# Free bytes between the tiles of a conditional-MoE kernel: other residues modulo 256

## The diff under test

Five tiles that nothing uses are added between the others: in order 32, 192, 32, 192 and 64 bytes of each partition.

```diff
+        sb("x_offset", [P, 8])
         x_in = sb("x_in", [P, ITEMS * IC])
         x_hi, x_lo = sb("x_hi", [P, ITEMS * IC], F32R), sb("x_lo", [P, ITEMS * IC], F32R)
...
         a_hi, a_lo = sb("a_hi", [P, H], F32R), sb("a_lo", [P, H], F32R)
+        sb("mixed_b_offset", [P, 48])
         mixed_b_hi, mixed_b_lo = sb("mixed_b_hi", [P, 2 * H], F32R), sb("mixed_b_lo", [P, 2 * H], F32R)
         base = sb("base", [P, KH * H])
         w0 = sb("w0", [P, 2, KH * H])
         mixed_b = w0[:, 0, :]
+        sb("w0_offset", [P, 8])
         w0_hi, w0_lo = sb("w0_hi", [P, 2, KH * H], F32R), sb("w0_lo", [P, 2, KH * H], F32R)
         x1 = sb("x1", [P, 2 * ITEMS * IC])
...
         s_raw = sb("s_raw", [P, CW])
+        sb("s_offset", [P, 48])
         s_hi, s_lo = sb("s_hi", [P, CHUNKS, CW], F32R), sb("s_lo", [P, CHUNKS, CW], F32R)
+        sb("w_offset", [P, 16])
         w_raw = sb("w_raw", [P, RAW, QW])
         w_hi, w_lo = sb("w_hi", [P, SPLIT, QW], F32R), sb("w_lo", [P, SPLIT, QW], F32R)
```

## The program it belongs to

```python
def _L0_cond_ref(x, w, W_base, b_base, As, Bs):
    out = jnp.einsum('btc,oc->bto', x, W_base) + b_base
    h = jnp.einsum('btc,erc->bter', x, As)
    lora = jnp.einsum('bter,eor,be->bto', h, Bs, w)
    return out + lora * 2.0

def _gemma_mlp(x, gate_w, up_w, down_w):
    g = jnp.einsum('bsh,hi->bsi', x, gate_w)
    u = jnp.einsum('bsh,hi->bsi', x, up_w)
    return jnp.einsum('bsi,ih->bsh', jax.nn.gelu(g, approximate=True) * u, down_w)

# _L1_cond_ref: dense_w holds the two routing weights of each item, else zeros
    out = sum over e of dense_w[:, e] * _gemma_mlp(x, skill_gate[e], skill_up[e], skill_down[e])
    out = out + _gemma_mlp(x, shared_gate, shared_up, shared_down)

x = x + _L0_cond_ref(x, cond_8, ...)
x = x + _L1_cond_ref(x, cond_8, ...)
```

## Baseline

| | |
|---|---|
| profiled execution, its own time | 430.8 us |
| its span | 428.8 us |
| TensorE matmuls busy | 421.5 us (98%), 3082 matmuls |
| TensorE weight loads busy | 393.8 us (92%), overlapping the matmuls |
| VectorE, ScalarE busy | 282.5 us (66%), 230.1 us (54%) |
| chain that ended last | PE 97%, DVE 1%, DMA 1% |
| granted TensorE clock, mean | 0.998 of full speed |
| matmuls of 512 columns (shared weights) | 564 |
| matmuls of 256 columns, experts' weights | 2304 |
| matmuls of 256 columns, W0 and A | 96 and 48 |

### Its profile

How to read it: one execution, slowest core, us unless ns; L and a number is a source line. 1 busy time by engine, 2 the same in 40 slices (tenths; PEclk the granted TensorE clock), 3 DMA queues, 4 the chain that set the end, 5 groups by cost and what they waited for, 6 DMA issues and landing times.

```text
span 428.8 us, 7970 instructions
## 1 busy us (share of the span) xinstructions
PE 421.5 (98%) x3082; PEld 393.8 (92%) x3082; DVE 282.5 (66%) x369; ACT 230.1 (54%) x302; POOL 4.9 (1%) x9
## 2 busy tenths in 40 slices
PE   8899999999999999999999999999999999999996
PEld 6899999999999999999999999999999999999995
DVE  6899584886667476476567847568556666665643
ACT  5686474565556445465445745356545545555441
POOL 2100000000000000000000000000000000000000
PEclk9999999999999999999999999999999999999999
DMA  4874541383444443134544323424433543332001
GB/s 155 315 249 169 186 185 50 134 311 116 174 133 145 144 147 116 65 115 149 196 148 150 120 83 139 148 75 124 144 108 140 197 147 121 106 141 76 2 0 50
DMA packets 14082, 58.72 MB, mean 137 GB/s; under 512 B 1376, under 2 KB 3680, under 8 KB 14048
## 3 DMA queue, kind: packets, MB, share of 16 engines
q1 hardware_dynamic: 14048, 58.24, 39.1%
HBM read 56.14 MB, written 2.10 MB: 136 GB/s over the span
## 4 chain that ended last, share of the span: by engine, by line
PE 97%; DVE 1%; DMA 1%; issue 0%
PE gate_ps L527 10%; PE up_ps L527 10%; PE out_ps L527 10%; PE up_ps L528 10%; PE gate_ps L528 10%; PE gate_ps L529 10%; PE up_ps L529 10%; PE out_ps L529 10%; PE out_ps L528 10%; PE l_ps L527 1%; PE l_ps L528 1%; PE l_ps L529 1%; PE out_ps L651 1%; DMA small_in<-small 1%; DVE x L421 0%; DVE y L446 0%
## 5 line engine op out<-in xcount | busy, mean ns | idle before, releaser
L388 DVE TENSOR_TENSOR w_lo<-w_raw,w_hi 128x1536 fp32r<-128x1536 f32 x64 | 112.2, 1753 | 4.8 <-ACT w_hi L290 4.7
L297 ACT ACTIVATE gelu<-gate_ps 128x512 f32<-128x512 f32 x96 | 57.1, 595 | 97.7 <-PE gate_ps L529 97.7
L290 ACT ACTIVATE w_hi<-w_raw 128x1536 fp32r<-128x1536 f32 x64 | 94.9, 1483 | 0.1
L309 ACT ACTIVATE hid_hi<-hid 128x512 fp32r<-128x512 f32 x96 | 60.6, 632 | 62.3 <-DVE hid L457 43.2
L460 DVE SCALAR_TENSOR_TENSOR hid<-gelu,route_w,up_ps 128x512 f32<-128x512 f32 x64 | 47.7, 745 | 68.4 <-PE up_ps L529 43.7
L388 DVE TENSOR_TENSOR hid_lo<-hid,hid_hi 128x512 fp32r<-128x512 f32 x96 | 66.0, 687 | 19.0 <-ACT hid_hi L309 19.0
L527 PE MATMUL gate_ps<-x_hi,w_lo 128*128 128x256 f32 x256 | 71.0, 277 | 0.0
L527 PE MATMUL out_ps<-hid_hi,w_lo 128*128 128x256 f32 x256 | 70.9, 277 | 0.0
L528 PE MATMUL gate_ps<-x_lo,w_hi 128*128 128x256 f32 x256 | 70.9, 277 | 0.0
L529 PE MATMUL gate_ps<-x_hi,w_hi 128*128 128x256 f32 x256 | 70.9, 277 | 0.0
L528 PE MATMUL up_ps<-x_lo,w_hi 128*128 128x256 f32 x256 | 70.9, 277 | 0.0
(11 more groups left out here) (78 smaller groups left out, 623.9 us busy)
## 6 DMA issues: line engine op xcount, KB each, us to landing
w_raw<-experts SPq DMA_DIRECT2D x64, 768.0 KB, 4.4
s_raw<-shared SPq DMA_DIRECT2D x8, 384.0 KB, 3.3
x_in<-x SPq DMA_DIRECT2D x4, 512.0 KB, 5.0
outT<-y SPq DMA_DIRECT2D x8, 256.0 KB, 2.7
small_in<-small SPq DMA_DIRECT2D x1, 293.0 KB, 2.9
base<-base_wT SPq DMA_DIRECT2D x1, 256.0 KB, 4.4
```

The costliest lines, as they stand in the source:

```text
L290: nc.scalar.activation(w_hi[:, r % SPLIT, :], w_raw[:, r % RAW, :], ACT.Copy).then_inc(w_hi_done, 1)
L297: nc.scalar.activation(gelu[:, s % 2, :], gate_ps[s % 2][:], ACT.Gelu_apprx_tanh) \
L309: nc.scalar.activation(hid_hi[:, s % HB, :], hid[:, s % 2, :], ACT.Copy).then_inc(hid_hi_done, 1)
L388: return nc.vector.tensor_tensor(out, value, hi.bitcast(F32), ALU.subtract)
```

## Measured

The edit cost 1.3% of the run time.

The changed kernel takes 436.67 us (median of 4 runs, 436.39 to 437.10), the kernel before in the same comparison 430.73 us (430.52 to 431.33): an estimated ratio of 1.0132, 95% interval 1.0119 to 1.0146. It is slower by 5.94 us; 423.5 us had been forecast.

What follows compares the result with a forecast made beforehand. TensorE, busy 98% of the span, was taken as the bound. Shared matmuls' 7.2 us plus about 0.7 us for layer 0 and the low-rank product gave 430.7 - 7.9 = 422.8 us; trimmed to 423.5 us, range 421.0 to 431.0.

Steps and rivals of the forecast that it cites:

- the 2304 matmuls on experts' weights: Experts' products: their weights keep 192 bytes from x1 and hid, so these matmuls were claimed not to move, at 113.3 ns.
- TensorE as the bound: Whole kernel: TensorE, busy 98% of the span, sets the end; only shorter time between matmul starts can help.
- a distance in bytes fixes a spacing: All matmuls: the residue modulo 256 between weights and data matters; 256 columns take 282 and 283 ns where experts' take 277.
- Layer 0's move, booked as a gain: Layer 0: W0 going from 160 to 192 bytes was to save time, within about 0.7 us shared with the low-rank product.
- The gain on shared matmuls: Shared weights at 0 bytes: 564 matmuls of 512 columns each save 12.8 ns, giving 7.2 us.
- the 0.7 us forecast for layer 0 and the low-rank product: Layer 0 and low-rank product: 96 and 48 matmuls of 256 columns at 192 bytes save about 0.7 us.
- the weaker gain: Shared 512-column matmuls: falling only to twice 113.3 ns would give 3.4 us.
- The way to a slower kernel that was named: Shared 512-column matmuls: residue 0 costs each 6 ns, 3.4 us less the 0.7, time 433.4 us; chance of slower 0.15.

## Afterwards

### Why the prediction was wrong

The prediction added up what each moved group of matmuls would save and held the 2304 matmuls on experts' weights fixed, because the distance of these weights from the data they meet (x1, the output of layer 0, and hid, the hidden values) stays at 192 bytes modulo 256. That is the step that failed. The main cause of the outcome is that just these matmuls went from mostly 113 ns to 118 ns from start to start, +9.05 us over the trace, with the same distance in bytes: moving the shared expert's weights changed what runs ahead of them, and what runs ahead decides which of two spacings they keep.

- TensorE as the bound held. It is busy 98% of the span before and after, and the distances from start to start on it add up to about the measured 5.94 us: +5.95 us without the opening matmuls, whose waits add some tenths in the profiled executions.
- That a distance in bytes fixes a spacing is only half true. Experts' matmuls at one distance have two stable spacings, 113 and 118 ns, and keep the one that the block before handed them. The kernel before already had both: 2042 of them at 115 ns or less and 257 at 116 to 121 ns, 180 of the latter behind the low-rank product. The prediction had the spacing from one stretch of the timeline, all of it in the faster one, and took it for a constant of the address.
- With the shared weights at 0 bytes from x1 and hid, every shared step (a step on the shared expert) handed on the slower spacing: with these weights moved alone the kernel took 436.94 us, and not one of the experts' distances stayed at 113 ns. Three extra 512-column matmuls with operands 192 bytes apart, put behind 13 of the shared steps of the changed kernel, turned 923 of the experts' distances back to 115 ns or less, with no address changed (441.40 us in one run, 9.13 us of it the added matmuls themselves). That shows that what ran before decides, not the layout of the experts' tiles; whether the distance or the number of the added matmuls did it is open. 512 bytes put ahead of all tiles of the kernel before changed nothing (430.85 us).
- Layer 0's move, booked as a gain, is a second cause that suffices by itself: moved alone, layer 0 gave 438.02 us. It became quicker (its block of 24 took 2.74 instead of 2.85 us where the faster spacing came in), but the shared step behind it then alternates between about 231 and 236 ns in the other order, and behind that step the experts' matmuls are in the slower spacing. Over the traces of the eight variants of this kernel the last 512-column distance ahead of an experts' step was 233 to 237 ns each of the 119 times that the faster spacing followed, and 225 to 231 ns each of the 137 times that the slower did. In the whole change layer 0's move adds nothing: the experts' distances sum to 271.33 us with it and without it, since the shared steps at 0 bytes have already done it. So putting back the shared weights alone did not help: 437.57 us.
- The low-rank product's move was harmless: moved alone it gave 430.75 us, a ratio of 0.9999.
- The gain on shared matmuls was real and mis-sized. 7.2 us were forecast, by taking them down to the 16 cycles beyond one per column that the narrow ones show. Gate and up fell from 233.3 to 226.6 ns (2.51 us), out from 232.7 to 231.3 ns (0.28 us): 2.8 us in all. The gate and up products got just the weaker gain that the prediction named beside it, twice the 113.3 ns of a narrow matmul.
- Of the 0.7 us forecast for layer 0 and the low-rank product 0.3 came; between steps layer 0 was in the slower spacing for its whole length. The forecast had read the 5 ns between layer 0's matmuls and the experts' (282 against 277 ns) as the price of the address; at 192 bytes layer 0 still takes 281 ns, as the experts' matmuls in the slower spacing do.
- The way to a slower kernel that was named, that 0 bytes would cost the 512-column matmuls more as it seemed to cost the narrow ones, was the wrong one: they got quicker.

### What to carry to other kernels

Where TensorE runs back to back, a matmul's spacing can depend on the matmuls before it, so a layout is not judged group by group: look at how many spacings one group has over the whole trace and what stands ahead of each change. A rise of some ns in a group that the edit didn't touch is a reason to read block after block from the first place where two timelines part. Undoing one part may then show no recovery though that part is a cause, because another part leads into the same state; each part has to be tried alone as well.

### What the runs showed of the hardware

With weights and moving operand 192 bytes apart modulo 256, a stream of 256-column float32r matmuls, a new weight load for each, settled at 113 or at 118 ns from start to start, at a granted clock of 1.00 in both. In the slower one every third weight load is recorded as 192 ns instead of 188; in the experts' products of the changed kernel it is always the same one of the three, which lifts that group's mean. Weight loads by form, changed kernel:
```profile
L533 PEld LDWEIGHTS gate_ps<-x_lo,w_hi 128*128 128x128 f32 x256 | 49.0, 191 | 0.0
...
L532 PEld LDWEIGHTS gate_ps<-x_hi,w_lo 128*128 128x128 f32 x256 | 48.2, 188 | 0.1
```
The matmuls of 512 columns mostly alternate between 231 and 236 ns at 192 bytes and hold 226 to 227 ns at 0 bytes in the gate and up products. What makes the two spacings and the order of the alternation inside TensorE no run here shows, and distances other than 0, 160 and 192 bytes were not tried.

The Trainium skill says in "SBUF — State Buffer", section "Who interferes with whom", that TensorE has two independent read ports, one for the moving operand and one for weight loads, and that it waits for no one. This case's traces don't bear out that the two streams run free of each other: with the shared weights moved from 192 to 0 bytes, and no other distance changed, their gate and up products went from 233.3 to 226.6 ns.

The Trainium skill's "TensorE: Matmul & The Clock Gate", section "Back-to-back issue gap", gives 262 cycles for 256 columns and 518 for 512, as the gap of a matmul by itself, without a budget for weight loads. The bfloat16 matmuls on the idle tile, which keep TensorE busy before the data are there, agree, 28 of 46 of them 108 to 110 ns apart where 262 cycles at 2.4 GHz are 109; the float32r ones lie above, 113 or 118 ns, and 226 to 236 ns where 518 cycles are 216.
